# ScalarE takes over 384 single-row fetches in each of two message-passing hops

## The chip, the cores and the metric

One core of one Trainium2 chip runs the whole kernel. The metric is device time in microseconds (us) of one launch, the median over runs. The engines are TensorE (PE), VectorE (DVE), ScalarE (ACT), GpSimd (POOL) and SyncE (SP); a "q" behind an engine's name in a row of the profile stands for its sequencer, which issues DMAs and waits.

## The reference

A graph with 100000 nodes of 16 features and 50000 edges, sorted by target. First an attention layer over edges, then two SAGE convolutions; both layers take the layernorm of their input and are added to it.

```python
h = jnp.maximum(_layernorm(x, axis=-1), 0.0)
x = x + _L0_gnn_ref(h, edge_attr_16, W_msg, b_msg, W_attn, b_attn, src, dst)   # softmax over a target's edges
h = jnp.maximum(_layernorm(x, axis=-1), 0.0)
x = x + _L1_gnn_ref(h, edge_index, W1_l, b1, W1_r, W2_l, b2, W2_r)

def _sage_conv(x, edge_index, W_l, b, W_r, num_nodes):
    src, dst = (edge_index[0], edge_index[1])
    msg_sum = jax.ops.segment_sum(x[src], dst, num_segments=num_nodes)
    deg = jax.ops.segment_sum(jnp.ones((edge_index.shape[1],), x.dtype), dst, num_segments=num_nodes)
    agg = msg_sum / jnp.maximum(deg, 1.0)[:, None]
    return agg @ W_l + b + x @ W_r
```

`_L1_gnn_ref` is `_sage_conv`, a relu and a second `_sage_conv`.

## The kernel before

The edges are cut into NI = 49 iterations of 1024 edges, each of T = 8 tiles of 128 edges; the last iteration has 848 real edges (ROWS). Sums over a target's edges are scans along the sorted edges, which start anew where the target changes (a mask row, `keep_d`). What a target has got stands at its last edge.

Four stages follow one another: the setup and the attention layer (`setup`, `edge_softmax`), the first hop (`first_hop`), and in `hop_and_nodes` the second hop and then the nodes. A barrier stands between the first hop and `hop_and_nodes`; within `hop_and_nodes` there is none.

*First hop.* For each edge the row of its source in the table `f_tab` is needed: 16 numbers and a 17th, the source's own place in a table by edges. GpSimd fetches 128 rows with one indirect DMA, eight in an iteration, for the iterations 0 to 47 (L828 to L835). It fetches into `g_all`, which has room for all edges, so it waits only for its own DMAs of four iterations earlier. SyncE fetches the 848 rows of the last iteration one by one: it loads 16 sources into registers (L816) and issues one DMA a row (L819). When they have landed, it writes their 17th numbers to `place_d` in HBM (L822). VectorE adds the input and takes the layernorm (`norm`, L934 to L947), with two ScalarE instructions in the middle (`layernorm_rstd`, L309 and L311); TensorE transposes, VectorE scans (L956), TensorE transposes back, VectorE divides (L961, L963). VectorE's order is written out: in round i it scans and divides iteration i-1, then norms iteration i; the norm of the last iteration, with SyncE's rows, is put in round 45 (EARLY). ScalarE's order in iteration i: the two layernorm instructions, the store of the means of iteration i-1 to `a_tab` (L847), the load of the mask row of iteration i+1 (L843); in iteration 8 also 20 small weight loads (L861).

*Second hop.* GpSimd fetches the rows of `a_tab` by the 17th numbers (L1152), again eight DMAs an iteration for the iterations 0 to 47, into `stage_all`; SyncE fetches 848 rows with the numbers of `place_d` (L1095 to L1104). In each iteration TensorE transposes (L1242), ScalarE copies to SBUF (L1194), TensorE multiplies (L1248), ScalarE takes the relu (L1198), TensorE multiplies (L1254), VectorE scans (L1321), TensorE transposes back (L1263), VectorE divides (L1324). TensorE does all of iteration i ahead of iteration i+1. ScalarE loads the mask row of iteration i+1 ahead of the copy of iteration i, and for that it waits until the buffer is free, that is, for the scan of iteration i-1:

```python
def load_keep(i):
    if i >= 2:
        act.wait_ge(acc_done, i - 1)
    act.dma_start(keep_b[:, i % 2, :], row_slice(keep_d, i, F)).then_inc(keep_full[i % 2], 16)
```

After its 384 gathers GpSimd scatters both hops' means from `ag_all` to the rows of the nodes in `ag_tab` (L1169), 387 indirect DMAs; the scatter of iteration i waits for the mean of iteration i alone.

*Nodes.* 26 blocks, of which 23 are wide (4096 nodes). SyncE waits until all means of the second hop are there (L1128, L1129). Then, for each block m, it waits until GpSimd's scatters have got far enough (`placed`), loads the block's rows of `ag_tab` (L1088) and the nodes of block m+2, stores block m-1, and in the blocks 0 to 19 scatters itself 24 rows of the last iteration, one by one (L1121 to L1124; 464 rows in all). ScalarE, TensorE and VectorE compute a block: copy (L1204), transposes (L1280), two multiplications (L1291, L1303), additions (L1347, L1349).

Of the kernel before, what the change touches and what calls it, by code (L numbers as in the profile page):

```python
# [8 lines left out]
i32 = mybir.dt.int32  # L9
# [4 lines left out]
P = 128  # L14
N, E, F = 100000, 50000, 16
# [29 lines left out]
ROWS = E - LAST  # L45
BATCH = 16
EARLY = 3
SHARE_OUT = 24
BY_POOL = 3
OUT0 = BY_POOL * P  # L50
# [20 lines left out]
    return 16 * sum(len(real_tiles(k)) for k in range(i % RING, i + 1, RING))  # L71


def tiles_of(i):
    return slice(i * T, (i + 1) * T)

# [11 lines left out]
def gnn_program(nc, x, src, dst, efeat, w_msg, b_msg, w_attn, b_attn, w1l, b1, w1r, w2l, b2, w2r, out):  # L88
    keep_d = nc.dram_tensor("keep_d", (1, EP), f32).ap()
    last_d = nc.dram_tensor("last_d", (1, ROWS), i32).ap()  # L90
    place_d = nc.dram_tensor("place_d", (1, (T - 1) * P), i32).ap()
    mask_d = nc.dram_tensor("mask_d", (1, EP), f32).ap()
    f_tab = nc.dram_tensor("f_tab", (N + EP, XW), f32).ap()
    a_tab = nc.dram_tensor("a_tab", (EP + P, F), f32).ap()
    ag_tab = nc.dram_tensor("ag_tab", (N + EP, LK), f32).ap()

    with ExitStack() as ctx:
        def sb(name, shape, dt=f32):
            return ctx.enter_context(nc.sbuf_tensor(name, shape, dt))

        def sem(name):
            return ctx.enter_context(nc.semaphore(name))

        gate, pool_gate = sem("gate"), sem("pool_gate")
        ident = sb("ident", [P, P])
        ones3 = sb("ones3", [3, P], bf16)
        wts = sb("wts", [SK, CH])
        out_sum = sb("out_sum", [P, F])
        w1 = sb("w1", [P, P])
        b1c = sb("b1c", [P, 1])  # L110
        epsc = sb("epsc", [P, 1])
        w2g = sb("w2g", [P, G, F])
        w2n = sb("w2n", [P, G * F])
        b2r = sb("b2r", [3, NK * F], bf16)
        src_t = sb("src_t", [P, NTL], i32)
        row_t = sb("row_t", [P, NTL], i32)
        x_all = sb("x_all", [P, NTL, F])

        x_full = [sem(f"x_full{k}") for k in range(RING)]

        setup(nc, pool_gate, x, src, dst, last_d, keep_d, mask_d, a_tab, w_msg, b_msg, w_attn, b_attn,
              ident, wts, out_sum, epsc, src_t, row_t, x_all, x_full)
        edge_softmax(nc, gate, pool_gate, x, efeat, mask_d, f_tab, ag_tab, ident, epsc, wts, out_sum, src_t, row_t, x_all, x_full)
        with ExitStack() as hops:
            def hsb(name, shape, dt=f32):
                return hops.enter_context(nc.sbuf_tensor(name, shape, dt))

            g_all = hsb("g_all", [P, NTL, XW])
            stage_all = hsb("stage_all", [P, NTL, LK])
            ag_all = hsb("ag_all", [P, NTL, LK])  # L130
            rc_all = hsb("rc_all", [P, NTL])
            need = hsb("need", [1, NT], i32)
            first_hop(nc, gate, pool_gate, src, place_d, dst, w1l, b1, w1r, w2l, b2, w2r, ones3, w1, b1c, w2g, w2n, b2r, f_tab, a_tab, keep_d, ident, epsc, src_t, need, x_all, g_all, stage_all, ag_all, rc_all)
            hop_and_nodes(nc, gate, pool_gate, last_d, place_d, x, f_tab, a_tab, ag_tab, keep_d, out, ident, epsc, ones3, w1, b1c, w2g, w2n, b2r,
                          row_t, need, x_all, g_all, stage_all, ag_all, rc_all)


# [614 lines left out]
                            norm(1, name)  # L752


def first_hop(nc, gate, pool_gate, src, place_d, dst, w1l, b1, w1r, w2l, b2, w2r, ones3, w1, b1c, w2g, w2n, b2r, f_tab, a_tab, keep_d, ident, epsc, src_t, need, x_all, g_all, stage_all, ag_all, rc_all):
    ctx = ExitStack()
    with ctx:
        def sb(name, shape, dt=f32):
# [2 lines left out]
        def sem(name):  # L761
            return ctx.enter_context(nc.semaphore(name))
# [16 lines left out]

        g_full = [sem(f"h1_g_full{k}") for k in range(RING)]  # L780
        s_loaded, rows_full, p_stored = sem("h1_s_loaded"), sem("h1_rows_full"), sem("h1_p_stored")
        keep_full = [sem(f"h1_keep_full{k}") for k in range(2)]
        ls = layernorm_sems(sem, "h1")
        cleared, x1_done, tr_done, acc_done, bk_done, rc_done, mean_done, stored = (
# [18 lines left out]
        with nc.Block() as block:  # L803
            @block.sync
            def _(sp):
                full = E // CHUNK
                sp.wait_ge(cleared, 3)
                sp.dma_start(dstn[0:full, :], dst[0:full * CHUNK].rearrange("(c e) -> c e", e=CHUNK)).then_inc(d_loaded, 16)
                sp.dma_start(dstn[full:NC, 0:E - full * CHUNK], dst[full * CHUNK:E].rearrange("(c e) -> c e", c=1)).then_inc(d_loaded, 16)
                sp.dma_start(src_r[:, :], src[LAST:E].rearrange("(o e) -> o e", o=1)).then_inc(s_loaded, 16)  # L810
                sp.wait_ge(s_loaded, 16)
                numbers = [sp.alloc_register(f"source{k}") for k in range(BATCH)]
                for e in range(ROWS):

                    if e % BATCH == 0:
                        sp.load(numbers, src_r[0:1, e:e + BATCH])  # L816
                    row = sp.snap(numbers[e % BATCH], min_val=0, max_val=N - 1)
                    t, p = (LAST + e) // P, e % P
                    sp.dma_start(g_all[p:p + 1, t, :], f_tab[bass.ds(row, 1), :]).then_inc(rows_full, 16)  # L819
                sp.wait_ge(rows_full, 16 * ROWS)  # L820
                with nc.allow_non_contiguous_dma(reason="one number of each row"):
                    sp.dma_start(place_d.rearrange("o (t p) -> p (o t)", p=P), g_all[:, (NI - 1) * T:NTL - 1, F].bitcast(i32)).then_inc(p_stored, 16)  # L822
                sp.wait_ge(p_stored, 16)

            @block.gpsimd
            def _(pool):
                nc.gpsimd.iota(until[:, 0:LEAD], [[P * NK, LEAD]], base=P * NK, channel_multiplier=0).then_inc(ends_set, 1)
                for i in range(NI - 1):  # L828
                    if i >= RING:
                        pool.wait_ge(g_full[i % RING], landed(i - RING))  # L830
                    pool.sem_inc(pool_gate, 1)
                    for t in real_tiles(i):
                        k = i * T + t
                        pool.indirect_dma_start(g_all[:, k, :], None, f_tab[0:N, :], bass.IndirectOffsetOnAxis(ap=src_t[:, k:k + 1], axis=0)) \  # L834
                            .then_inc(g_full[i % RING], 16)  # L835

            @block.scalar
            def _(act):
# [6 lines left out]
                def store_means(i):  # L845
                    act.wait_ge(mean_done, i + 1)
                    act.dma_start(table_rows(a_tab, i), ag_all[:, tiles_of(i), 0:F]).then_inc(stored, 16)  # L847

                act.wait_ge(cleared, 4)
                for i in range(NI):  # L850
                    if i < 2:
                        load_keep(i)
                    layernorm_rstd(nc, act, ls, i + 1, epsc, vs[:, :], lnv[:, :], rs[:, :])
                    if i >= 1:
                        store_means(i - 1)
                        if i + 1 < NI:
                            load_keep(i + 1)
                    if i == 8:
                        act.wait_ge(w_cleared, 1)
                        for to, frm in layer_weights():  # L860
                            act.dma_start(to, frm).then_inc(l_loaded, 16)  # L861
# [41 lines left out]
            def _(dve):  # L903
# [29 lines left out]

                def norm(i):  # L934
                    if i < NI - 1:
                        dve.wait_ge(g_full[i % RING], landed(i))
                    else:
                        dve.wait_ge(rows_full, 16 * ROWS)
                    n = turn_of(i)
# [52 lines left out]
                        needs()  # L992


def hop_and_nodes(nc, gate, pool_gate, last_d, place_d, x, f_tab, a_tab, ag_tab, keep_d, out, ident, epsc, ones3, w1, b1c, w2g, w2n, b2r,
                  row_t, need, x_all, g_all, stage_all, ag_all, rc_all):

    K = NK
# [13 lines left out]
    with ctx:  # L1012
# [19 lines left out]
        n_rows = sb("n_rows", [P, KG * P])  # L1032
        place = n_rows[0:1, 0:ROWS].bitcast(i32)
        n_hid = sb("n_hid", [P, KG * P])
        o_b = sb("n_o", [P, S, K, F])
        to_row = sb("h2_to_row", [1, 2, SHARE_OUT], i32)
        two = ps("h2_two", [P, 2 * CHUNK])
# [30 lines left out]
        with nc.Block() as block:  # L1068
# [76 lines left out]
            def _(pool):  # L1145
                def gather(i):
                    if i >= RING:
                        pool.wait_ge(g_full[i % RING], landed(i - RING))
                    pool.sem_inc(pool_gate, 1)  # L1149
                    for t in real_tiles(i):  # L1150
                        k = i * T + t
                        pool.indirect_dma_start(stage_all[:, k, F:LK], None, a_tab,  # L1152
                                                bass.IndirectOffsetOnAxis(ap=g_all[:, k, F:XW].bitcast(i32), axis=0)) \
# [27 lines left out]
            def _(act):  # L1181
                def load_keep(i):
                    if i >= 2:
                        act.wait_ge(acc_done, i - 1)
                    act.dma_start(keep_b[:, i % 2, :], row_slice(keep_d, i, F)).then_inc(keep_full[i % 2], 16)

                load_keep(0)
                for i in range(NI):
                    if i + 1 < NI:
                        load_keep(i + 1)  # L1190
                    act.wait_ge(tr_done, i + 1)
                    if i > 0:
                        act.wait_ge(hid_ready, i)
# [38 lines left out]
            def _(pe):  # L1232
                def forth(i):
                    if i < NI - 1:
                        pe.wait_ge(g_full[i % RING], landed(i))
                    else:
                        pe.wait_ge(rows_full, 16 * ROWS)
                    if i > 0:
# [141 lines left out]
```

## Time and profile before

| | |
|---|---|
| median of 3 runs | 2782.45 us (2782.24 to 2786.85) |
| the profiled execution, its own time | 2783.26 us |
| its span, first to last instruction | 2781.5 us |
| first gather of the first hop | at 1272.3 us |
| first and last gather of the second hop | at 1775.1 and 2253.2 us |
| first and last scatter | at 2254.5 and 2751.9 us |
| last mean of the second hop | at 2275.4 us |
| GpSimd busy | 2100.6 us (76%) |
| TensorE, VectorE, ScalarE busy | 1840.1, 1760.0, 1002.6 us |

Times in rows are us from the span's start; durations of single instructions are in ns where a row says "mean ns" or "min/median/max". "Idle" is the time in which an engine stood still ahead of an instruction, and behind the arrow stands what ended it; "issue" means that nothing in the profile held it. The issuing of DMAs, register loads and waits are not counted as busy time of ScalarE or SyncE.

### The profile page before, as it was taken

To read this page: it belongs to the slowest core of one execution; us is meant where nothing else is said; L and a number is where in the kernel's file an instruction comes from. 1 tells how busy PE (TensorE), PEld (TensorE's weight loads), DVE (VectorE), ACT (ScalarE), POOL (GpSimd) and SP (SyncE) were. 2 spreads that over 40 slices of the span, in tenths; PEclk is the share of its full clock that TensorE was granted. 3 is DMA by queue.
4 is the path that set the end of the run, shared out by engine and by line. 5 is a ranking of instruction groups with operands and counts; after the bars stand their busy time and mean duration, and the time that the engine had idled before them with its cause. 6 is when DMAs were issued, how large, how long until landed. Compare 5 with 4: busy or idle time off the path is not lost. (4 is left out here: it accounts for less than half of the span.)

```text
span 2781.5 us, 30840 instructions
## 1 busy us (share of the span) xinstructions
PE 1840.1 (66%) x6019; PEld 1033.3 (37%) x6019; DVE 1760.0 (63%) x2466; ACT 1002.6 (36%) x2115; POOL 2100.6 (76%) x2120
## 2 busy tenths in 40 slices
PE   5999999999999999981222222356665645344355
PEld 2454554554545545451111111233333323222233
DVE  6999999999999999993655444322222232222222
ACT  3766776667667676660000000000000011111111
POOL 6788888888888888756777777577777777777774
PEclk9999999999999999999999999965656555555555
DMA  5331111111111111101211112111111112122222
GB/s 188 100 98 27 31 32 31 32 30 25 32 32 32 31 24 32 31 11 17 21 21 21 22 21 21 17 14 14 14 14 14 30 30 86 57 88 71 85 76 61
DMA packets 197630, 113.65 MB, mean 41 GB/s; under 512 B 142817, under 2 KB 174903, under 8 KB 196418
## 3 DMA queue, kind: packets, MB, share of 16 engines
q1 hardware_dynamic: 80892, 82.03, 9.8%
q0 software_dynamic: 62048, 19.58, 6.5%
q10 hardware_dynamic: 54502, 10.08, 2.1%
q14 instruction: 136, 1.11, 0.1%
q8 instruction: 52, 0.85, 0.1%
HBM read 72.00 MB, written 39.51 MB: 40 GB/s over the span
## 5 line engine op out<-in xcount | busy, mean ns | idle before, releaser
L1169 POOL DMA_INDIRECT ag_tab<-ag_all,row_t x387 | 380.6, 984 | 118.0 <-issue 117.1
L1152 POOL DMA_INDIRECT stage_all<-a_tab,g_all x384 | 362.3, 943 | 137.2 <-issue 116.8
L447 POOL DMA_INDIRECT f_tab<-f_all,row_t x392 | 391.8, 999 | 96.1 <-issue 92.8
L432 POOL DMA_INDIRECT x_all<-in_x,src_t x384 | 370.6, 965 | 120.3 <-issue 100.6
L834 POOL DMA_INDIRECT g_all<-f_tab,src_t x384 | 365.6, 952 | 117.5 <-issue 117.5
L585 PE MATMUL p_e<-rows,wts 17*128 17x512 f32 x392 | 402.9, 1129 | 30.9 <-ACT al L508 30.9
L580 PE MATMUL p_hb<-rows,wts 16*128 16x512 f32 x392 | 404.4, 1133 | 9.2 <-issue 4.7
L589 PE MATMUL p_wm<-rows,wts 17*128 17x512 f32 x392 | 401.4, 1125 | 3.6 <-DVE e L647 3.6
L600 PEld LDWEIGHTS p_f<-out_sum,ratio 128*128 128x128 f32 x1568 | 341.8, 330 | 152.4 <-issue 152.4
L600 PE MATMUL p_f<-out_sum,ratio 128*128 128x16 f32 x1568 | 352.3, 375 | 7.9 <-ACT f_all L527 7.9
L1321 DVE TENSOR_TENSOR_SCAN h_acc<-h_keep,h_acc,h_two 16x1024 f32<-16x1024 f32 x49 | 114.4, 2334 | 320.4 <-PE h_two L1254 320.4
L879 PE MATMUL h_pt<-ident,stage_all 128*17 128x128 f32 x392 | 91.6, 414 | 249.5 <-DVE stage_all L321 249.5
L456 POOL TENSOR_TENSOR ratio<-n,rec 128x512 f32<-128x512 f32 x171 | 217.8, 1274 | 45.8 <-DVE n L691 38.6
L662 DVE TENSOR_TENSOR_SCAN w<-p_e,w,mask_b 128x512 f32<-128x512 f32 x196 | 249.8, 1274 | 0.1
L677 DVE TENSOR_TENSOR_SCAN s<-al,s,p_p 128x512 f32<-128x512 f32 x196 | 248.6, 1268 | 0.0
L691 DVE TENSOR_TENSOR_SCAN n<-al,n,p_p 128x512 f32<-128x512 f32 x196 | 245.6, 1253 | 0.1
L507 ACT ACTIVATE p_p<-p_e 128x512 f32<-128x512 f32 x196 | 114.1, 582 | 289.9 <-DVE p_e L668 289.9
L1280 PE MATMUL h_two<-ident,n_stage 128*128 128x128 f32 x197 | 48.0, 424 | 227.1 <-issue 211.0
L1254 PE MATMUL h_two<-h_hid,w2g 128*16 128x128 f32 x784 | 167.0, 401 | 32.2 <-ACT h_hid L1198 32.2
L309 ACT ACTIVATE h_lnv<-h_vs,epsc 128x8 f32<-128x8 f32 x49 | 14.7, 300 | 478.7 <-DVE h_vs L296 478.7
L1194 ACT ACTIVATE h_rows<-h_four 128x256 f32<-128x256 f32 x49 | 18.8, 383 | 399.2 <-PE h_four L1242 399.2
L585 PEld LDWEIGHTS p_e<-rows,wts 17*128 17x128 f32 x392 | 97.4, 307 | 160.7 <-issue 160.7
(132 smaller groups left out, 3175.1 us busy)
## 6 DMA issues: line engine op xcount, KB each, us to landing
mask_b<-mask_d SPq DMA_DIRECT2D x49, 512.0 KB, 3.8
g_all<-f_tab SPq DMA_DIRECT2D x848, 0.1 KB
stage_all<-a_tab SPq DMA_DIRECT2D x848, 0.1 KB
ag_tab<-zeros SPq DMA_DIRECT2D x8, 1568.0 KB, 8.0
x_all<-ag_tab SPq DMA_DIRECT2D x23, 512.0 KB, 3.8
ag_tab<-ag_all SPq DMA_DIRECT2D x464, 0.1 KB
f_tab<-none_rows SPq DMA_DIRECT2D x8, 833.0 KB, 8.8
x_all<-in_x,src_t POOLq DMA_INDIRECT x392, 2.4
```

The source lines that it names most:

```text
L432: pool.indirect_dma_start(x_all[:, k, :], None, x, bass.IndirectOffsetOnAxis(ap=src_t[:, k:k + 1], axis=0)) \
L447: pool.indirect_dma_start(f_tab, bass.IndirectOffsetOnAxis(ap=row_t[:, k:k + 1], axis=0), f_all[:, k, :], None) \
L580: nc.tensor.matmul(p_hb[:, :], wts[H0:SK, cols], rows[H0:SK, i % 2, q, :], start=True, stop=True).then_inc(hb_ready, 1)
L585: nc.tensor.matmul(p_e[:, g % 2, :], wts[0:EK, cols], rows[0:EK, i % 2, q, :], start=True, stop=True).then_inc(wa_ready, 1)
L589: nc.tensor.matmul(p_wm[:, :], wts[M0:M0 + EK, cols], rows[M0:M0 + EK, i % 2, q, :], start=True, stop=True).then_inc(wm_ready, 1)
L600: last = nc.tensor.matmul(p_f[:, to:to + F], ratio[:, 2 * q + half, j * P:(j + 1) * P], out_sum[:, :], start=(half == 0), stop=(half == 1))
L662: nc.vector.tensor_tensor_scan(w[:, half, to + 1:to + CHUNK + 1], p_e[:, g % 2, :], mask_b[:, i % 2, lo:lo + CHUNK], w[:, half, to:to + 1] ...
L677: nc.vector.tensor_tensor_scan(s[:, g % U, :], al[:, g % 2, :], p_p[:, g % 2, :], s[:, (g + 2) % U, CHUNK - 1:CHUNK], ALU.mult, ALU.add) \
L691: nc.vector.tensor_tensor_scan(n[:, g % U, :], al[:, g % 2, :], p_p[:, g % 2, :], n[:, (g + 2) % U, CHUNK - 1:CHUNK], ALU.mult, ALU.add) \
L834: pool.indirect_dma_start(g_all[:, k, :], None, f_tab[0:N, :], bass.IndirectOffsetOnAxis(ap=src_t[:, k:k + 1], axis=0)) \
L1152: pool.indirect_dma_start(stage_all[:, k, F:LK], None, a_tab, bass.IndirectOffsetOnAxis(ap=g_all[:, k, F:XW].bitcast(i32), axis=0)) \
L1169: pool.indirect_dma_start(ag_tab, bass.IndirectOffsetOnAxis(ap=row_t[:, k:k + 1], axis=0), ag_all[:, k, :], None) \
```

## The change

The last three of the eight gathers of iteration 47 (the last but one) are taken from GpSimd in both hops. ScalarE fetches these 3 x 128 = 384 rows one by one, as SyncE does its own: in groups of eight, with one load of eight registers and eight DMAs, two groups in iteration 0 and one in each of the iterations 1 to 46. In the first hop the group stands behind the mask load and ahead of the next iteration's layernorm instructions, in the second hop between the mask load and the copy. The consumers of iteration 47 wait for these rows too. Their 17th numbers go through a second HBM row, `place_a`; SyncE writes it with `place_d`, and now waits for ScalarE's rows ahead of both.

```diff
+BY_ACT = 3
+FIRST_A = (NI - 1) * T - BY_ACT
+ROWS_A = BY_ACT * P
+EACH_A = 8
+def gathered(i):
+    return landed(i) - (16 * BY_ACT if i == NI - 2 else 0)
+def pool_tiles(i):
+    return range(T - BY_ACT if i == NI - 2 else T)
...
 # first_hop, sync
                 sp.wait_ge(rows_full, 16 * ROWS)
+                sp.wait_ge(a_rows, 16 * ROWS_A)
+                with nc.allow_non_contiguous_dma(reason="one number of each row"):
+                    sp.dma_start(place_a.rearrange("o (t p) -> p (o t)", p=P), g_all[:, FIRST_A:FIRST_A + BY_ACT, F].bitcast(i32)).then_inc(p_stored, 16)
                 with nc.allow_non_contiguous_dma(reason="one number of each row"):
                     sp.dma_start(place_d.rearrange("o (t p) -> p (o t)", p=P), g_all[:, (NI - 1) * T:NTL - 1, F].bitcast(i32)).then_inc(p_stored, 16)
-                sp.wait_ge(p_stored, 16)
+                sp.wait_ge(p_stored, 16 * 2)
 # first_hop, gpsimd (and the same in hop_and_nodes)
-                    for t in real_tiles(i):
+                    for t in pool_tiles(i):
 # first_hop, scalar
+                numbers = [act.alloc_register(f"a_source{k}") for k in range(EACH_A)]
+                def fetch_rows(b):
+                    act.load(numbers, src_a[0:1, b * EACH_A:(b + 1) * EACH_A])
+                    for k in range(EACH_A):
+                        row = act.snap(numbers[k], min_val=0, max_val=N - 1)
+                        t, p = FIRST_A + (b * EACH_A + k) // P, (b * EACH_A + k) % P
+                        act.dma_start(g_all[p:p + 1, t, :], f_tab[bass.ds(row, 1), :]).then_inc(a_rows, 16)
                 act.wait_ge(cleared, 4)
+                act.dma_start(src_a[:, :], src[FIRST_A * P:FIRST_A * P + ROWS_A].rearrange("(o e) -> o e", o=1)).then_inc(a_loaded, 16)
                 for i in range(NI):
...
                             load_keep(i + 1)
+                    if i == 0:
+                        act.wait_ge(a_loaded, 16)
+                    for b in range(i + (i > 0), min(i + 2, ROWS_A // EACH_A)):
+                        fetch_rows(b)
                     if i == 8:
 # first_hop, vector (norm; in hop_and_nodes the same in TensorE's forth)
-                        dve.wait_ge(g_full[i % RING], landed(i))
+                        dve.wait_ge(g_full[i % RING], gathered(i))
+                        if i == NI - 2:
+                            dve.wait_ge(a_rows, 16 * ROWS_A)
 # hop_and_nodes, scalar
+        of_a = n_hid[0:1, 0:ROWS_A].bitcast(i32)
+                def fetch_rows(b):
+                    act.load(numbers, of_a[0:1, b * EACH_A:(b + 1) * EACH_A])
+                    for k in range(EACH_A):
+                        row = act.snap(numbers[k], min_val=0, max_val=EP + P - 1)
+                        t, p = FIRST_A + (b * EACH_A + k) // P, (b * EACH_A + k) % P
+                        act.dma_start(stage_all[p:p + 1, t, F:LK], a_tab[bass.ds(row, 1), :]).then_inc(a_rows, 16)
+                act.dma_start(of_a, place_a).then_inc(a_loaded, 16)
                 load_keep(0)
+                act.wait_ge(a_loaded, 16)
                 for i in range(NI):
                     if i + 1 < NI:
                         load_keep(i + 1)
+                    for b in range(i + (i > 0), min(i + 2, ROWS_A // EACH_A)):
+                        fetch_rows(b)
                     act.wait_ge(tr_done, i + 1)
```

## Rows read from the trace of the kernel before

**Rows 1.** Page, costliest groups: busy us, mean ns, then idle before.

```profile
L1169 POOL DMA_INDIRECT ag_tab<-ag_all,row_t x387 | 380.6, 984 | 118.0 <-issue 117.1
L1152 POOL DMA_INDIRECT stage_all<-a_tab,g_all x384 | 362.3, 943 | 137.2 <-issue 116.8
```

**Rows 2.** Waits of SyncE: engine, line, releaser, us in total, times, longest.

```profile
SPq L1088 <- POOLq L1162: 148.3, 18, 18.0
...
SPq L1129 <- DVE ag_all L1324: 67.9, 1, 67.9
```

**Rows 3.** Timeline, end of first hop: start us, us, engine, line, operation, idle before.

```profile
1740.14 0.29 DVE L942 TENSOR_TENSOR h_x<-g_all,x_all 128x128 f32<-128x128 f32 x1 [5.44 <-DMA g_all<-f_tab,src_t]
...
1749.48 0.45 ACTq L843 DMA_DIRECT2D h_keep<-keep_d  x1
...
1750.53 0.30 ACT L309 ACTIVATE h_lnv<-h_vs,epsc 128x8 f32<-128x8 f32 x1 [5.81 <-DVE h_vs L296]
...
1753.80 0.94 POOL L834 DMA_INDIRECT g_all<-f_tab,src_t  x1 [0.30 <-issue]
...
1757.42 0.28 DVE L942 TENSOR_TENSOR h_x<-g_all,x_all 128x128 f32<-128x128 f32 x1
```

**Rows 4.** Timeline of the second hop: its first iteration, and iterations 45 and 46.

```profile
1786.96 0.38 ACT L1194 ACTIVATE h_rows<-h_four 128x256 f32<-128x256 f32 x1 [27.39 <-PE h_four L1242]
...
1792.31 2.33 DVE L1321 TENSOR_TENSOR_SCAN h_acc<-h_keep,h_acc,h_two 16x1024 f32<-16x1024 f32 x1 [15.67 <-PE h_two L1254]
...
2242.25 2.33 DVE L1321 TENSOR_TENSOR_SCAN h_acc<-h_keep,h_acc,h_two 16x1024 f32<-16x1024 f32 x1 [6.59 <-PE h_two L1254]
...
2244.62 0.31 ACTq L1185 DMA_DIRECT2D h_keep<-keep_d  x1
...
2246.40 0.38 ACT L1194 ACTIVATE h_rows<-h_four 128x256 f32<-128x256 f32 x1 [7.75 <-PE h_four L1242]
...
2252.36 2.33 DVE L1321 TENSOR_TENSOR_SCAN h_acc<-h_keep,h_acc,h_two 16x1024 f32<-16x1024 f32 x1 [6.66 <-PE h_two L1254]
```

**Rows 5.** Single lines: duration ns min/median/max, first and last start us.

```profile
L1121 SPq TENSOR_LOAD <-h_to_row x58: 528/786/1728, 2288.4 to 2680.6; - x58
...
L819 SPq DMA_DIRECT2D g_all<-f_tab x848: 224/225/307, 1289.7 to 1720.5; - x170
...
L1185 ACTq DMA_DIRECT2D h_keep<-keep_d x49: 308/309/443, 1774.4 to 2254.7; - x49
...
L861 ACTq DMA_DIRECT2D w2n<-in_L_gnn_W_r x4: 442/443/490, 1370.0 to 1377.1; - x4
```

**Rows 6.** Timeline of SyncE in the node stage, blocks 14 and 15.

```profile
2572.60 0.37 SPq L1088 DMA_DIRECT2D x_all<-ag_tab  x1
...
2576.40 11.97 SPq L1124 DMA_DIRECT2D ag_tab<-ag_all  x24
2589.25 0.38 SPq L1088 DMA_DIRECT2D x_all<-ag_tab  x1
```

**Rows 7.** Timeline of TensorE in the node stage, block 14, then blocks 22 and 23.

```profile
2577.17 1.94 PE L1280 MATMUL h_two<-ident,n_stage 128*128 128x128 f32 x8 [4.83 <-issue]
...
2584.85 2.05 PE L1303 MATMUL h_back<-w2n,n_hid 128*128 128x64 f32 x16
...
2744.80 1.94 PE L1280 MATMUL h_two<-ident,n_stage 128*128 128x128 f32 x8 [8.55 <-issue]
...
2756.50 1.27 PE L1280 MATMUL h_two<-ident,n_stage 128*128 128x128 f32 x5
```

**Rows 8.** Single line, the means of the second hop, columns as in 5.

```profile
L1324 DVE TENSOR_TENSOR ag_all<-h_back,rc_all x49: 290/291/292, 1795.8 to 2275.4; 128x128 f32<-128x128 f32 x49
```

**Rows 9.** DMA issues: engine, operation, count, KB each, us to landing.

```profile
place_d<-g_all SPq DMA_DIRECT2D x1, 3.5 KB, 11.6
```

**Rows 10.** SyncE's row issues while ScalarE issues 20 loads, and just before.

```profile
L819 SPq DMA_DIRECT2D g_all<-f_tab x20: 224/225/265, 1368.1 to 1377.3; - x20
...
L819 SPq DMA_DIRECT2D g_all<-f_tab x19: 224/225/265, 1358.2 to 1367.3; - x19
```

More of the change, by code:

```diff
@@ L90, in gnn_program @@
     last_d = nc.dram_tensor("last_d", (1, ROWS), i32).ap()
+    place_a = nc.dram_tensor("place_a", (1, ROWS_A), i32).ap()
     place_d = nc.dram_tensor("place_d", (1, (T - 1) * P), i32).ap()
@@ L132, in gnn_program @@
             need = hsb("need", [1, NT], i32)
-            first_hop(nc, gate, pool_gate, src, place_d, dst, w1l, b1, w1r, w2l, b2, w2r, ones3, w1, b1c, w2g, w2n, b2r, f_tab, a_tab, keep_d, ident, epsc, src_t, need, x_all, g_all, stage_all, ag_all, rc_all)
-            hop_and_nodes(nc, gate, pool_gate, last_d, place_d, x, f_tab, a_tab, ag_tab, keep_d, out, ident, epsc, ones3, w1, b1c, w2g, w2n, b2r,
+            first_hop(nc, gate, pool_gate, src, place_a, place_d, dst, w1l, b1, w1r, w2l, b2, w2r, ones3, w1, b1c, w2g, w2n, b2r, f_tab, a_tab, keep_d, ident, epsc, src_t, need, x_all, g_all, stage_all, ag_all, rc_all)
+            hop_and_nodes(nc, gate, pool_gate, place_a, last_d, place_d, x, f_tab, a_tab, ag_tab, keep_d, out, ident, epsc, ones3, w1, b1c, w2g, w2n, b2r,
                           row_t, need, x_all, g_all, stage_all, ag_all, rc_all)
@@ L752, in _, with first_hop @@
                             norm(1, name)
-def first_hop(nc, gate, pool_gate, src, place_d, dst, w1l, b1, w1r, w2l, b2, w2r, ones3, w1, b1c, w2g, w2n, b2r, f_tab, a_tab, keep_d, ident, epsc, src_t, need, x_all, g_all, stage_all, ag_all, rc_all):
+def first_hop(nc, gate, pool_gate, src, place_a, place_d, dst, w1l, b1, w1r, w2l, b2, w2r, ones3, w1, b1c, w2g, w2n, b2r, f_tab, a_tab, keep_d, ident, epsc, src_t, need, x_all, g_all, stage_all, ag_all, rc_all):
     ctx = ExitStack()
@@ L781, in first_hop @@
         s_loaded, rows_full, p_stored = sem("h1_s_loaded"), sem("h1_rows_full"), sem("h1_p_stored")
+        a_loaded, a_rows = sem("h1_a_loaded"), sem("h1_a_rows")
+        src_a = sb("h1_src_a", [1, ROWS_A], i32)
         keep_full = [sem(f"h1_keep_full{k}") for k in range(2)]
@@ L992, in _, with hop_and_nodes @@
                         needs()
-def hop_and_nodes(nc, gate, pool_gate, last_d, place_d, x, f_tab, a_tab, ag_tab, keep_d, out, ident, epsc, ones3, w1, b1c, w2g, w2n, b2r,
+def hop_and_nodes(nc, gate, pool_gate, place_a, last_d, place_d, x, f_tab, a_tab, ag_tab, keep_d, out, ident, epsc, ones3, w1, b1c, w2g, w2n, b2r,
                   row_t, need, x_all, g_all, stage_all, ag_all, rc_all):
@@ L1034, in hop_and_nodes @@
         n_hid = sb("n_hid", [P, KG * P])
+        of_a = n_hid[0:1, 0:ROWS_A].bitcast(i32)
+        a_loaded, a_rows = sem("h2_a_loaded"), sem("h2_a_rows")
         o_b = sb("n_o", [P, S, K, F])
@@ L1149, in gather @@
                     pool.sem_inc(pool_gate, 1)
-                    for t in real_tiles(i):
+                    for t in pool_tiles(i):
                         k = i * T + t
@@ L1185, in load_keep @@
                     act.dma_start(keep_b[:, i % 2, :], row_slice(keep_d, i, F)).then_inc(keep_full[i % 2], 16)
+                numbers = [act.alloc_register(f"a_place{k}") for k in range(EACH_A)]
+                def fetch_rows(b):
[5 more added lines that the diff above has]
+                act.dma_start(of_a, place_a).then_inc(a_loaded, 16)
                 load_keep(0)
+                act.wait_ge(a_loaded, 16)
                 for i in range(NI):
@@ L1234, in forth @@
                     if i < NI - 1:
-                        pe.wait_ge(g_full[i % RING], landed(i))
+                        pe.wait_ge(g_full[i % RING], gathered(i))
+                        if i == NI - 2:
+                            pe.wait_ge(a_rows, 16 * ROWS_A)
                     else:
```

## The prediction

> **What bounds the kernel now.** I read the page first, for which engine works without a gap; then SyncE's waits, for who holds it; then the timeline at the three places that the change touches: the last iterations of the first hop, one iteration of the second hop, a block of the node stage. GpSimd is the engine without gaps. Its gathers of the second hop and the scatters behind them stand back to back with about 0.3 us of "issue" between two of them [rows 1], so one indirect DMA costs 0.94 + 0.30 = 1.25 us in the hops (0.98 + 0.30 in the scatters). From the first gather of the second hop to the last scatter GpSimd is one unbroken row of work, and the node stage hangs on it: SyncE waits 148.3 us in 18 waits for scatters (the wait ahead of L1088), and before that 67.9 us for the last mean of the second hop, which GpSimd doesn't need [rows 2].
>
> That second number is the one to look at. The second hop's arithmetic (TensorE, ScalarE, VectorE) isn't what GpSimd waits for: the gathers go to a buffer for all edges, and the first scatter needs only the first mean. But SyncE starts the node stage only when the last mean is there (L1128, L1129). So the hop's arithmetic may run late up to a point, and then it takes over as the bound.
>
> How late? The last mean stands at 2275.7 [rows 8]. A node block that doesn't wait for GpSimd takes SyncE 16.65 us from one load of edges to the next (2572.60 to 2589.25), most of it 24 rows that it scatters one by one in 11.97 us [rows 6]; SyncE does this for blocks 0 to 19. So without GpSimd the end would stand at: last mean + 0.9 to the first load (as from a block's last row, 2588.37, to the next load at 2589.25) + 19 x 16.65 = 316.4 to the load of block 19 + 4.6 from a load to that block's first TensorE work (2572.60 to 2577.17) + 4 x 11.7 for the four wide blocks 19 to 22, which TensorE then does one behind the other (2744.80 to 2756.50) [rows 7] + 25.0 from 2756.50 to the end of the span at 2781.5. That is the last mean + 393.7: 2669.4 now. The kernel ends at 2781.5, so the second hop's arithmetic has 112 us of room, and no more.
>
> **The change part by part.** *GpSimd* loses three gathers in each hop: 3 x 1.25 = 3.74 us a hop [rows 1, 3].
>
> *First hop, its gathers.* The gain is not on the path. The last gather is issued at 1753.80, and VectorE takes up the iteration at 1757.42 without idle time ahead of it: it came straight from the iteration before, whose chain started late because of the wait of 5.44 us at 1740.14 [rows 3]. That wait is the one iteration in which place_d is written, 896 numbers one by one in 11.6 us [rows 9]. I count nothing for the three gathers here.
>
> *First hop, ScalarE.* A fetch of eight rows is a load of eight registers and eight times register work and a DMA issue, all in ScalarE's order. SyncE shows the price: 0.79 us for a load of eight numbers (528 ns at least) [rows 5], and 24 rows with two such loads in 11.97 us, so (11.97 - 1.58) / 24 = 0.43 us a row [rows 6]. Eight rows: 0.79 + 3.44 = 4.23 us. The trace has no such row on ScalarE. The bounds: SyncE's issue alone is 225 ns, ScalarE's issue of the mask row over 16 partitions 309 ns, its issues of the small weights, one behind the other, 443 ns [rows 5]. One row to one partition is the form that SyncE issues in 225, so I take 0.43, and keep 0.43 + 0.08 and 0.43 + 0.22 for the range. In most iterations this lies in the time in which ScalarE waits for the next iteration; at iteration 8 it stands ahead of the 20 weight DMAs, whose 9 us then end about 3 us too late for one iteration, and this is made up since VectorE, not GpSimd, loses it. In the last round it is not hidden: ScalarE issues the mask load at 1749.48 for 0.45 us, then would fetch from 1749.9 to 1754.2, and only then serve the layernorm that asks for it at 1750.53 [rows 3]. From there VectorE, TensorE and ScalarE follow one another without slack to the end of the hop: **+3.7 us**. On the other side this hop can gain at most the three gathers, 3.74, if ScalarE's rows cost nothing.
>
> *First hop, SyncE.* place_d is now written behind ScalarE's last row, with place_a: 1280 numbers, scaled from 11.6 us about 16.6. Started at 1756, they land at 1773, before the end of the hop at 1774.4 + 3.7 (the first issue of L1185) [rows 5]. It costs nothing as long as that cover of 5 us holds, and the excess otherwise. SyncE's own 848 rows are as before; the last goes out at 1720.5 [rows 5], and VectorE takes them right behind the iteration that it starts at 1740.14 [rows 3].
>
> *Second hop, ScalarE: the main term.* In iteration i ScalarE first issues the next mask load, and this waits for the scan of iteration i-1 (L1184). The fetch is put behind that wait and ahead of the copy of the transposed rows (L1194). So it can't run while ScalarE idles earlier; it runs between the end of one scan and the copy. Queued behind it are the copy and the relu; TensorE waits for both, VectorE's scan for TensorE, and the next fetch for the scan: a ring. One round now: scan ends at 2244.58, mask load from 2244.62 to 2244.93, copy at 2246.40, next scan ends at 2254.69 [rows 4]. From copy to scan end it is 8.29 us late in the hop, 7.68 in the first iteration (1786.96 to 1794.64); worked out over the 46 iterations that get a fetch behind a scan, the mean is 8.16. After: 0.04 + 0.31 + 0.03 + 4.23 = 4.61 us from scan end to copy, where it is 1.8 now, so a round takes 4.61 + 8.16 = 12.77. A round now takes (2275.4 - 1795.8) / 48 = 9.99 [rows 8], set by GpSimd. So each of the 46 iterations with a fetch behind a scan gets 2.78 us longer: **46 x 2.78 = 128 us**. Iteration 0 has two fetches and no scan ahead of it; they end at about 1785.5, under the gathers that the copy at 1786.96 waits for. The bounds: with a load of 0.53 it is 12 us less; with issues of 0.31 it is 46 x 8 x 0.085 = 31 us more.
>
> The trace has 0.79 us for a load of eight numbers, though on SyncE [rows 5]. The Trainium skill's page "DMA: Bandwidth & Descriptors", section "Latency and other measured facts", puts a tensor_load at no less than about 600 ns; by that figure alone the estimate of the sum would be 46 x 0.19 = 9 us smaller.
>
> *Second hop, the rest.* GpSimd starts its scatters 3.74 us earlier than its own gathers would have let it, which gives back what the first hop lost: on GpSimd's path the end is 2781.5 + 3.7 - 3.74, unchanged.
>
> *The sum.* The last mean comes at 2275.7 + 3.7 + 128 = 2407.4; the room of 112 us is used up; the end is 2407.4 + 393.7 = 2801.1, **19.6 us later** than the span of 2781.5. The profiled execution took 2783.26 with a span of 2781.5, and the median of the runs is 2782.45, 0.8 less: 2802. SyncE's row-by-row scatters and TensorE's blocks are late next, at 16.65 and 11.7 us a block. The last four blocks took only 9.7 us each where TensorE ran faster (2577.17 to 2586.90) [rows 7]; that would take 8 us off.
>
> **The rivals.** *The lateness is absorbed.* The second hop's arithmetic comes late by less than 112 us, and GpSimd's scatters still set the end. The point: 46 x d + 3.7 = 112, a round that is 2.36 us longer instead of 2.78, so a fetch of 3.8 us or less, or node blocks that SyncE passes 1 us faster. For it: the load's 0.53 and the faster TensorE together would do it. Against it: SyncE's own pace is steady. Then only 3.7 lost and 3.74 gained are left: 2782, no change.
>
> *It does what three gathers fewer a hop suggest.* ScalarE's issues cost it next to nothing, and both hops shrink: 2782.45 - 2 x 3.74 = 2775. Against it is every price in rows 5, and that VectorE, not the gathers, ends the first hop [rows 3]. The Trainium skill's page "DMA: Bandwidth & Descriptors", section "Issuing engines are not separate DMA queues", holds that issuing from several engines saves only the sequencer's time, which is usually small beside the DMA; by that rule the fetch would weigh nothing, and this rival's 2775 would follow. The rows give 0.43 us for one row, but eight in order, inside a ring.
>
> *ScalarE issues at the price of its weight loads.* 443 ns instead of 225: 0.65 a row, 1.74 us more a round, 46 x 1.74 = 80 us: 2882. For it: these are ScalarE's only issues one behind the other. Against it: they go to 16 or 32 partitions.
>
> *ScalarE's issues slow SyncE's.* Then SyncE's rows for the last iteration end too late in the first hop. While ScalarE issued its 20 weight loads SyncE got 20 rows out in 9.3 us, and 19 in the 9.3 us before [rows 10]; so I give it little. If 384 issues cost SyncE 0.1 us each, its rows would come 38 us later against the some 17 us between their end and their use: about 20 us more on top, 2822.
>
> **How the numbers follow.** Forecast as summed: 0.66; the costly issues 0.09; SyncE slowed 0.04; absorbed 0.16; both hops shorter 0.05. A measurement of this kernel tells 0.2%, 5.6 us, from no change. Slower is the sum of the first three, 0.79; same is the absorbed case, 0.16; faster 0.05. The range goes from 2779, just under the absorbed case, to 2840, which takes in the forecast with issues of 0.31 us (2833) and a little of a slower load; it leaves out 2775 and 2882. The forecast's own range is 2790 to 2833.
>
> **What would show it.** Right: copies of the second hop's rows (L1194 of before) spaced by 12.8 us instead of 10, with ScalarE's issues ending just ahead of each; the last mean near 2407; SyncE's wait for scatters (148.3 us now) nearly gone, its wait for the last mean grown to about 200; GpSimd done some 48 us before the end of the span; loads of edges spaced by 16.7 us throughout. In the first hop, the layernorm at about 1750 served 3.7 us late, behind the last eight issues. Wrong: copies spaced by 10 us, or waits for scatters that are still there in the last blocks; or a node stage that is paced otherwise when GpSimd is out of its way, since the 393.7 us are pieced together from single blocks.

## The result, and the profile after

The changed kernel takes 2801.82 us (median of 4 runs, 2799.51 to 2807.89) against 2784.65 for the kernel before in the same comparison (4 runs, 2782.24 to 2788.01): the ratio is 1.0064, with a 95% interval from 1.0051 to 1.0076. That is 17.2 us slower, where 19.6 were forecast. The profiled execution is the longest of the four, 2807.89 us with a span of 2806.1.

SyncE's waits, the rows that answer to [rows 2]:

```profile
SPq L1167 <- DVE ag_all L1378: 202.2, 1, 202.2
...
SPq L1126 <- POOLq L1200: 0.2, 1, 0.2
```

The 18 waits for scatters, 148.3 us, are gone, and the one wait for the last mean of the second hop has grown from 67.9 to 202.2 us. The node stage no longer hangs on GpSimd. The lines of GpSimd's last scatter and of the means, with duration in ns, first and last start in us, say the same:

```profile
L1207 POOL DMA_INDIRECT ag_tab<-ag_all,row_t x387: 954/958/1468, 2257.6 to 2756.9; - x194
...
L1378 DVE TENSOR_TENSOR ag_all<-h_back,rc_all x49: 291/292/292, 1802.7 to 2415.3; 128x128 f32<-128x128 f32 x49
```

GpSimd scatters its last tile at 2756.9, 49 us ahead of the end of the span. The last mean starts at 2415.3, where it was 2275.4 [rows 8], and a round of the second hop is now (2415.3 - 1802.7) / 48 = 12.76 us on average instead of 9.99. One such round in the timeline, the counterpart of [rows 4]:

```profile
2289.06 2.33 DVE L1375 TENSOR_TENSOR_SCAN h_acc<-h_keep,h_acc,h_two 16x1024 f32<-16x1024 f32 x1 [9.53 <-PE h_two L1308]
...
2291.43 0.33 ACTq L1223 DMA_DIRECT2D h_keep<-keep_d  x1
...
2292.68 3.25 ACTq L1233 DMA_DIRECT2D stage_all<-a_tab  x8
...
2296.03 0.38 ACT L1246 ACTIVATE h_rows<-h_four 128x256 f32<-128x256 f32 x1 [10.73 <-issue]
...
2301.28 2.33 DVE L1375 TENSOR_TENSOR_SCAN h_acc<-h_keep,h_acc,h_two 16x1024 f32<-16x1024 f32 x1 [8.40 <-PE h_two L1308]
```

The scan ends at 2291.39, the mask load goes out, then a register load, then eight rows until 2295.93, and only then comes the copy: 4.64 us after the scan, where it was 1.82. The copy's idle time is now ended by "issue", that is, by nothing that another engine did; before it was ended by TensorE's transposes. The prices of the fetch, by line, duration in ns:

```profile
L1229 ACTq TENSOR_LOAD <-n_hid x48: 729/734/828, 1783.4 to 2381.3; - x48
...
L1233 ACTq DMA_DIRECT2D stage_all<-a_tab x384: 231/234/541, 1784.3 to 2385.2; - x192
```

ScalarE issues a row in 234 ns (SyncE: 225) and loads eight registers in 0.73 us.

In the node stage SyncE now goes from load to load at its own pace (timeline of SyncE, the counterpart of [rows 6]), 16.90 us between these two, 2584.86 and 2601.76:

```profile
2584.86 0.37 SPq L1126 DMA_DIRECT2D x_all<-ag_tab  x1
...
2588.94 11.91 SPq L1162 DMA_DIRECT2D ag_tab<-ag_all  x24
2601.76 0.38 SPq L1126 DMA_DIRECT2D x_all<-ag_tab  x1
```

And TensorE's first work of the blocks 19 to 22, the answer to [rows 7]: 9.9, 9.6 and 11.7 us apart.

```profile
2740.40 1.94 PE L1334 MATMUL h_two<-ident,n_stage 128*128 128x128 f32 x8 [7.09 <-issue]
...
2750.26 1.04 PE L1334 MATMUL h_two<-ident,n_stage 128*128 128x128 f32 x8
...
2759.89 1.94 PE L1334 MATMUL h_two<-ident,n_stage 128*128 128x128 f32 x8 [2.30 <-issue]
...
2771.59 1.91 PE L1334 MATMUL h_two<-ident,n_stage 128*128 128x128 f32 x8
```

At the end of the first hop (timeline, the counterpart of [rows 3]) the layernorm of an iteration is served late, behind ScalarE's last eight rows, as foreseen. And there is a second loss that was not: TensorE does two of eight small transposes, stands still for 1.69 us with nothing in the profile that holds it, and does the other six.

```profile
1750.37 0.44 ACTq L862 DMA_DIRECT2D h_keep<-keep_d  x1
...
1752.11 3.55 ACTq L876 DMA_DIRECT2D g_all<-f_tab  x8
...
1755.70 0.30 ACT L323 ACTIVATE h_lnv<-h_vs,epsc 128x8 f32<-128x8 f32 x1 [10.12 <-issue]
...
1769.60 0.36 PE L922 MATMUL h_pb<-ident,h_acc 17*128 17x17 f32 x2 [2.52 <-DVE h_acc L992]
1771.65 0.82 PE L922 MATMUL h_pb<-ident,h_acc 17*128 17x17 f32 x6 [1.69 <-issue]
```

From the first gather of the first hop to the first of the second it is 510.2 us (1271.8 to 1782.0) instead of 502.8 (1272.3 to 1775.1).

### The profile page after: what moved, and what is told of

Read it like the earlier page. It is cut to its first block and busy times, and to the rows that moved or that the text cites. A ratio compares the mean times of both kernels' runs of the same rounds, so it can differ in the third digit from the quotient of the medians.

```text
span 2806.1 us, 33241 instructions
## 1 busy us (share of the span) xinstructions
PE 1827.4 (65%) x6019; PEld 1026.2 (37%) x6019; DVE 1759.8 (63%) x2466; ACT 1002.8 (36%) x2115; POOL 2099.4 (75%) x2114
## 5 line engine op out<-in xcount | busy, mean ns | idle before, releaser
L614 PEld LDWEIGHTS p_f<-out_sum,ratio 128*128 128x128 f32 x1568 | 341.8, 330 | 152.5 <-issue 152.5
L1302 PE MATMUL h_four<-h_rows,w 128*128 128x256 f32 x98 | 58.4, 700 | 173.3 <-ACT h_rows L1246 173.3
```

What stands on the lines that cost most here:

```text
L614: last = nc.tensor.matmul(p_f[:, to:to + F], ratio[:, 2 * q + half, j * P:(j + 1) * P], out_sum[:, :], start=(half == 0), stop=(half == 1))
```

## The experiments

The theory is the one of the forecast: the fetch lies inside the second hop's ring, every round gets longer by what sticks out, the node stage has room for 112 us of that, and the rest is time. The main rival is that each row has its price on ScalarE wherever it stands, through its issue or through contention. Ratios are against the kernel before in the same comparison, with a 95% interval.

### The fetch ahead of the wait

```diff
                 for i in range(NI):
-                    if i + 1 < NI:
-                        load_keep(i + 1)
                     for b in range(i + (i > 0), min(i + 2, ROWS_A // EACH_A)):
                         fetch_rows(b)
+                    if i + 1 < NI:
+                        load_keep(i + 1)
                     act.wait_ge(tr_done, i + 1)
```

> Second hop only: ScalarE's eight rows are fetched ahead of the mask load and its wait for the scan, not behind it; same rows, same count. Theory (the fetch lengthens the ring from scan to scan): the 4.3 us now run while VectorE scans, a round falls from 12.88 us back to 10, the last mean back to about 2280, SyncE waits for scatters again, and only the first hop's loss is left against three gathers saved: 2 to 3 us above the kernel before, 2785 to 2788. Rival (each fetched row has its price wherever it stands, 19 us over 768 rows, by issuing or by contention): no change, 2802.

2784.57 us, ratio 0.9997 (0.9988 to 1.0006). The same 768 rows, two lines exchanged, and the loss can't be seen any more; the rival's 2802 is excluded. Its timeline of one round, ScalarE's and VectorE's rows:

```profile
2238.80 3.53 ACTq L1233 DMA_DIRECT2D stage_all<-a_tab  x8
2241.80 2.33 DVE L1375 TENSOR_TENSOR_SCAN h_acc<-h_keep,h_acc,h_two 16x1024 f32<-16x1024 f32 x1 [5.98 <-PE h_two L1308]
2244.17 0.33 ACTq L1223 DMA_DIRECT2D h_keep<-keep_d  x1
...
2245.65 0.38 ACT L1246 ACTIVATE h_rows<-h_four 128x256 f32<-128x256 f32 x1 [7.27 <-PE h_four L1296]
```

The eight rows go out while TensorE multiplies and VectorE scans, and the copy waits for TensorE again. SyncE's waits are back to those of the kernel before:

```profile
SPq L1126 <- POOLq L1200: 142.2, 18, 18.5
...
SPq L1167 <- DVE ag_all L1378: 70.4, 1, 70.4
```

A round takes 10.0 us again. The time lies a little below the 2785 to 2788 that were expected. By the profiles 3.8 us more than before were due: the first hop is 510.4 us long, 7.6 more, and GpSimd saves 3.74. Measured is 0.3 less, with an interval from 3.3 less to 1.7 more. A part of this is that the profiled execution of the kernel before, 2783.26, lies 1.6 us under its median in this comparison; the rest isn't explained.

### Two tiles instead of three

```diff
-BY_ACT = 3
+BY_ACT = 2
```

> 256 rows instead of 384 in each hop (BY_ACT = 2), in the order of the change. 30 rounds of the second hop have a fetch behind a scan instead of 46. Theory (112 us of room): 30 x 2.9 = 87 us late, under the room, so GpSimd's scatters set the end again; the first hop's last rounds have no fetch any more: 2 x 1.25 us less than before at most in each hop, 2779 to 2783. Rival (a price in proportion to rows): two thirds of 19 us above before, about 2796.

2784.60 us, ratio 0.9998 (0.9989 to 1.0007): no loss, though the fetch stands behind the wait as in the change. The waits of SyncE:

```profile
SPq L1167 <- DVE ag_all L1378: 152.5, 1, 152.5
...
SPq L1126 <- POOLq L1200: 58.8, 6, 18.4
```

The means of the second hop:

```profile
L1378 DVE TENSOR_TENSOR ag_all<-h_back,rc_all x49: 291/292/293, 1797.7 to 2360.6; 128x128 f32<-128x128 f32 x49
```

The last mean starts at 2360.6, 85 us later than before, and SyncE waits for it for 152.5 us, but then it catches up with GpSimd and waits for scatters again, six times. So 85 us are within the room, as the theory has it; two thirds of the rows don't cost two thirds of the loss. The time lies above the 2779 to 2783 that were expected; the gain of up to 2.5 us a hop that stood in it isn't seen: the first hop is 504.3 us long, 1.5 more than before, and the interval has 2.5 us on either side.

### Sixteen rows a fetch

```diff
-EACH_A = 8
+EACH_1, EACH_2 = 8, 16
```

The first hop keeps eight rows a fetch; the second takes sixteen, in the same place as in the change.

> The changed kernel, with sixteen rows in a fetch of the second hop instead of eight: the same 384 rows, half as many register loads, in 22 rounds instead of 46, still behind the wait for the scan. Theory (what counts is what sticks out of the ring): a round with a fetch takes 12.9 + 0.44 + 8 x 0.43 = 16.8 us, 22 of them and 26 at 9.9: the last mean comes 13 us later than in the changed kernel, and past the room that is 13 us more in time: 2811 to 2818. Rival (issue time counts as such): 24 loads of 1.23 us instead of 48 of 0.8, 9 us less: 2793.

2816.73 us, ratio 1.0121 (1.0105 to 1.0136): 14.9 us above the changed kernel with the same rows and half the register loads. ScalarE's timeline, two rounds:

```profile
2025.55 6.44 ACTq L1234 DMA_DIRECT2D stage_all<-a_tab  x16
2032.08 0.38 ACT L1247 ACTIVATE h_rows<-h_four 128x256 f32<-128x256 f32 x1 [14.39 <-issue]
...
2042.16 6.73 ACTq L1234 DMA_DIRECT2D stage_all<-a_tab  x16
2048.99 0.38 ACT L1247 ACTIVATE h_rows<-h_four 128x256 f32<-128x256 f32 x1 [14.68 <-issue]
```

The round shown takes 16.91 us. The means of the second hop:

```profile
L1379 DVE TENSOR_TENSOR ag_all<-h_back,rc_all x49: 290/292/292, 1808.2 to 2430.5; 128x128 f32<-128x128 f32 x49
```

The last mean starts at 2430.5, 15.2 us later than in the changed kernel, and the median is longer by as much: past the room, a microsecond of lateness is about a microsecond of time. Between the profiles the spans differ by 8.9 us alone, since the changed kernel's is that of its longest execution. The run below is the changed kernel once more; against its profile the last mean comes 17.2 us later and the span is 15.9 us longer. The rival's 2793 is excluded. Some 5 of the 15.2 us arise in iteration 0, whose two fetches have 32 rows now: the first mean starts at 1808.2 instead of 1802.7. As to the rest, each round hides some 1.4 us of a fetch between the end of the scan and the copy; 22 rounds hide less than 46, so fewer and larger fetches are worse here.

### The register load twice

```diff
                     act.load(numbers, of_a[0:1, b * EACH_A:(b + 1) * EACH_A])
+                    act.load(numbers, of_a[0:1, b * EACH_A:(b + 1) * EACH_A])
```

> The second hop's load of eight registers is issued twice in each fetch, nothing else. Theory (past the room every us of a round counts 46 times): 46 x 0.75 to 0.85 = 35 to 39 us above the changed kernel, 2837 to 2841; a round of 13.7 us. Rival (the end is set elsewhere, by a node stage that got slower or by the first hop): under 5 us more, 2807 at most.

2801.66 us, ratio 1.0063 (1.0047 to 1.0079), the same as the changed kernel. It decides nothing: the second load overwrites the first, and only one of them is in the program, 48 loads in the trace and not 96:

```profile
L1230 ACTq TENSOR_LOAD <-n_hid x48: 722/733/827, 1782.3 to 2380.4; - x48
```

It stands as a repeat of the changed kernel, with a profile of an execution of 2800.86 us (span 2799.1) nearer to the median:

```profile
L1379 DVE TENSOR_TENSOR ag_all<-h_back,rc_all x49: 291/292/292, 1802.4 to 2413.3; 128x128 f32<-128x128 f32 x49
```

The question that it was to answer went to the run with sixteen rows.

### Only the first hop

```diff
 # hop_and_nodes: as in the kernel before
-                    for t in pool_tiles(i):
+                    for t in real_tiles(i):
...
-                    for b in range(i + (i > 0), min(i + 2, ROWS_A // EACH_A)):
-                        fetch_rows(b)
...
-                        pe.wait_ge(g_full[i % RING], gathered(i))
+                        pe.wait_ge(g_full[i % RING], landed(i))
```

> Only the first hop is changed; the second hop is that of the kernel before, with all its gathers on GpSimd. Theory: the first hop ends 4 to 7 us later, behind the fetches of its last two rounds, and the rest follows on GpSimd's path: 4 to 7 us above before, 2787 to 2791. Rival (the first hop costs nothing or gains, and the second hop alone makes the 19 us): 2779 to 2785.

2788.25 us, ratio 1.0015 (1.0005 to 1.0024), which is 4.2 us (1.4 to 6.7) more than before. The first hop's part of the change is a small loss of its own: in the profile 510.4 us from gather to gather. SyncE waits for scatters as before the change (147.0 us in 18 waits), so the end hangs on GpSimd, and a late start of the second hop goes through to it. The fetch ahead of the wait has the same first hop and three gathers fewer in the second; it is 3.7 us shorter (2784.57), which fits the 3.74 of the forecast.

### Twelve rows in the first hop, and the fetch ahead in the second

```diff
-EACH_A = 8
+EACH_1, EACH_2 = 12, 8
 # and the second hop's fetch ahead of load_keep, as above
```

> The fetch of the second hop stands ahead of the mask load, as in the run before, and the first hop fetches twelve rows in each of its first 31 iterations instead of eight in 47, so that none is left for its last rounds and place_a and place_d are written earlier. Theory (the first hop loses by the fetches of its last two rounds and by the late writes behind them): the first hop is 504 us long instead of 510 (gather to gather), as it is with 256 rows; 3.7 us gained in the second hop then stand alone: 2779 to 2782, against before 0.999. Rival (the first hop loses by the number of rows that ScalarE fetches there): 510 us again and no change against before.

2780.24 us, ratio 0.9983 (0.9974 to 0.9992): faster than the kernel before by 4.7 us (2.2 to 7.2). The first hop is 505.1 us long, 5 less than with eight rows, and TensorE's pause in the last rounds is not there; the row that answers to 1769.60 and 1771.65 above has all eight transposes in one piece:

```profile
1766.75 1.18 PE L923 MATMUL h_pb<-ident,h_acc 17*128 17x17 f32 x8 [2.52 <-DVE h_acc L993]
```

### Four tiles

```diff
-BY_ACT = 3
+BY_ACT = 4
...
-EACH_A = 8
+EACH_1, EACH_2 = 12, 12
 # the last group smaller; the second hop's fetch ahead of load_keep
```

> As the kernel with twelve rows, but four tiles (512 rows) instead of three, and twelve rows an iteration in the second hop too (43 groups). Theory: a group of twelve is 0.8 + 12 x 0.43 = 6 us, and from the relu to the end of the scan there are about 6 us, so a round stays at 10 us; one more gather saved in the second hop, 1.25 us less than with three tiles: 2778 to 2781. If the fetch sticks out by 1 us a round, 42 us are late, far under the room of 112, and nothing is lost. Rival (rows on ScalarE cost by their number): above the kernel with three tiles.

2780.61 us, ratio 0.9984 (0.9975 to 0.9993). No loss from a third more rows, against the rival; the further 1.25 us can't be told from the version with three tiles (the intervals are 5 us wide). A round stays at 9.95 us. Both versions beat the kernel before and the changed one.

## Why the prediction was right, and where it was off

The time came out at 2801.82 where 2802 was forecast. So close a hit is luck: the four runs lie between 2799.51 and 2807.89, and the kernel before is at 2784.65 in this comparison, so that the loss is 17.2 us instead of 19.6. The mechanism is shown, not only fitted: taken out of the ring, the fetch costs nothing that can be measured (2784.57); with 85 us of lateness nothing is lost (2784.60), with 140 us some 17 are, and 15 us more of lateness make 15 us more time (2816.73). That shows that the room exists. By the spans it is a little larger than the 112 us of the forecast: 139.9 us late and 24.6 longer leave 115 in the changed kernel, 137.9 late and 17.6 longer leave 120 in its repeat (the register load twice), 155.1 late and 33.5 longer leave 122 with sixteen rows. But single terms were off, the first two too low and the third too high. In the repeat they nearly cancel; in the profile above, of the longest execution, 5 us are left:

| term | forecast | in the profile above | in the repeat |
|---|---|---|---|
| first hop longer | 3.7 | 7.4 | 6.2 |
| 46 rounds longer | 128 | 133 (139.9 for the last mean, less 6.9 for the first) | 131 |
| last mean to the end | 393.7 | 390.5 | 385.5 |
| end of the span | 2801.1 | 2806.1 | 2799.1 |

- *First hop.* The step "then would fetch from 1749.9 to 1754.2, and only then serve the layernorm" was right in kind, and the term was sized too low: served at 1755.70, the layernorm waited 4.3 us (VectorE had asked at about 1751.4). Missed were the round before, where the fetch of the last group but one holds up the layernorm of the last iteration until 1745.05, which leaves 1.4 us, and TensorE's pause of 1.69. Together 7.4. The register loads there are longer than the 0.79 us taken:

```profile
L872 ACTq TENSOR_LOAD <-h_src_a x48: 747/1145/1233, 1287.4 to 1750.8; - x48
```

  Nearly all stand behind two DMAs of 128 and 17 partitions; the loads of the second hop, behind one DMA, take 0.73. That this is the reason isn't shown: the load of iteration 1, behind the same two, took 842 ns. The cover of place_a and place_d held: they land in 10.3 and 10.9 us (DMA issues of the changed kernel: KB each, us to landing), not in 16.6:

```profile
place_a<-g_all SPq DMA_DIRECT2D x1, 1.5 KB, 10.3
place_d<-g_all SPq DMA_DIRECT2D x1, 3.5 KB, 10.9
```

- *Gathers not on the path in the first hop.* Right: the version with twelve rows, whose fetches don't touch the last rounds, isn't shorter in the first hop than the kernel before (505.1 against 502.8), with three gathers less. Its gain of 4.7 us (2.2 to 7.2) has the 3.74 of the second hop within its interval; with the 2.3 us that the first hop loses by the profiles, 1.4 would be left, and so a part of the gain stays unexplained.
- *The row's price.* 0.43 us was taken from SyncE; ScalarE's issue is 234 ns against SyncE's 225, and from scan to copy it was 4.64 in the round shown, against 4.61. Over the 46 rounds with a fetch, from the copy at 1793.75 to that at 2385.58, a round took 12.87 us, against 12.77; 46 x 0.1 is most of the 5 us by which the main term was too low. The Trainium skill's page "DMA: Bandwidth & Descriptors", section "Latency and other measured facts", puts a register load at no less than about 600 ns; the load of 0.73 lies above that, but one of SyncE's took 528 ns [rows 5], and so 600 is no floor here. The two higher bounds (309 and 443 ns) belong to other shapes of DMA.
- *Node stage.* SyncE's pace of 16.65 held: 16.58 us a block from the load of block 2 at 2453.68 to that of block 18 at 2718.91. The step "4 x 11.7 for the four wide blocks" was too high: by about 2 us in three of the four in the profile above (9.9, 9.6, 11.7, and 9.8 from 2771.59 to block 23), and by 8.6 us in all in the repeat (11.7, 9.9, 9.5, 7.2). TensorE's clock differs there: the granted clock is 0.50 (1.2 GHz) in the blocks of 11.7 us, as in the row of the kernel before that the 11.7 came from, and 1.00 (2.4 GHz) in the repeat's last wide block, the fourth that TensorE does one behind the other:

```profile
2768.02 1.04 PE L1335 MATMUL h_two<-ident,n_stage 128*128 128x128 f32 x8
...
2775.19 0.72 PE L1335 MATMUL h_two<-ident,n_stage 128*128 128x128 f32 x5
```

  The prediction had named this case ("that would take 8 us off"), though its row of 9.7 us is block 14 and not the last four blocks.
- *The rivals.* The absorbed case is what two tiles do; its point was placed rightly. The costly issues are excluded by 234 ns, and the slowed SyncE by its rows, of which the last of the first hop goes out at 1720.4, where it was 1720.5 [rows 5]. The rule of the Trainium skill's page "DMA: Bandwidth & Descriptors", section "Issuing engines are not separate DMA queues", that issuing from several engines saves only the sequencer's time, usually small beside the DMA, agrees with the fetch ahead of the wait, which neither costs nor saves what could be measured; behind the wait the same issue time is what the kernel loses.

What stays open is TensorE's pause. When it begins, one instruction load is under way that takes far longer than in the kernel before. The DMA queues in a window of 8 us around the pause (1764 to 1772), with packets, MB and share of 16 engines, and then a window of 8 us at the same place in the kernel before (1757 to 1765):

```profile
q8 instruction: 1, 0.02, 3.0%
```

```profile
q8 instruction: 1, 0.02, 0.8%
```

3.0% of 16 x 8 us is 3.8 us for one load, against 1.0. It starts at 1766.27 and lands at 1770.10; TensorE stops at 1769.96 and goes on at 1771.65, 1.55 us after the landing. It is so in all five kernels whose first hop fetches eight rows: the load takes 3.7 to 4.3 us, TensorE pauses for 1.4 to 2.5 us, and it goes on 1.3 to 1.6 us after the load has landed. That ties the pause to the load. place_a and place_d are in flight when the load starts, 1280 numbers one by one, and in the runs where they are written some 36 us earlier (two tiles, twelve rows, four tiles) the load takes 0.9 to 1.4 us and the pause is missing. That the writes hold up the load is the likely reading; no run changes the time of the writes alone.

## What to carry to other kernels

DMA issue on a compute engine is work in that engine's order: before putting it into "idle" time, look at which wait stands ahead of it and who waits for what stands behind it. ScalarE idled for most of each 10 us round, and still 4 us of issuing made the round 2.9 us longer, because it was put behind the wait for the last step of the ring; two lines earlier it was free. And when a stage beside the critical path gets slower, work out how late it may be: below that point the lateness doesn't show in the time, beyond it about every microsecond counts.

## What the runs showed that was not expected

- A register load of eight numbers on ScalarE takes 0.73 us in the second hop, behind one DMA, and 1.15 us in the first, nearly always behind two; what makes the difference isn't shown.
- Numbers written one by one to HBM from 128 partitions don't take time in proportion: 384 and 896 together land in 10.3 and 10.9 us, where 896 alone took 11.6 [rows 9].
- One instruction load took 3.8 us instead of 1.0 while those numbers were in flight, and TensorE stood still until 1.55 us after it had landed.
- Block 22 of the node stage takes TensorE 11.7 us in the kernel before, at a granted clock of 0.50 [rows 7], and 7.2 us in the repeat of the changed kernel, at 1.00.
- A register load whose registers are overwritten before use isn't in the program: 48 loads stand in the trace, not 96.
